# One plan for all engines up to the A products: row numbers and gathers of A and B early on GpSimd, four split blocks

## The chip, the cores and the metric

One Trainium2 chip, all 8 of its cores, each with 4 of the 32 samples of the batch, and no core talks to another. The metric is device microseconds of one execution, taken on the slowest core, as the median of several runs.

## What is computed

Every core gets 4 of the 32 samples of x (128 channels, 2048 positions), adds to x the result of two layers, and gives it back. The reference, cut:

```python
# conditioned grouped convolution, 4 groups of 32 channels, 9 taps
out = conv(x, weight, groups=4, padding=4)
h = out + (c @ c_weight.T)[:, :, None] + bias[None, :, None]      # [n, 128, 2048]
# a dense layer over the 2048 positions, with a mixture of low-rank terms
y = h @ W_base.T + b_base                                         # 2048 x 2048
A, B = lora_A[active], lora_B[active]                             # 4 of 16, rank 8
z = einsum("bth,erh->bter", h, A)
alpha = softmax(log(prior[active] + 1e-12) + (h @ router_W.T + router_b)[active])
return x + y + einsum("bteo,bte->bto", einsum("bter,eor->bteo", z, B) * 2, alpha)
```

## The kernel before, in words

Every float32 operand goes to TensorE as two float16 parts, a high and a low one, with a power-of-two scale taken from the operand's largest column sum. For each operand that means a chain over four engines: ScalarE sums absolute values along the rows (`sum_x`, `sum_w`), VectorE turns the column and takes the maximum (`spread`), TensorE spreads it over the partitions by a product with ones (`bound`, which uses the banks E_ and Z in turn), VectorE takes the inverse and the scale (`take`, `scale`), ScalarE casts the scaled operand to float16 (`high_x`, `high_w`, `high_t`, `high_h`), VectorE makes the remainder (`low_x`, `low_w`, `low_t`, `low_h`). TensorE multiplies high by high, low by high and high by low.

*Convolution.* 16 parts `n` (sample n // 4, group pair n % 4 // 2, half of the positions n % 2), each three runs of 8 pairs of products into a PSUM bank (`conv_part`: high, taps, rest). They are staged by VectorE to `hs` (`stage`) and cast to `h16`. Loads, sums and casts go in nine steps (`STEPS`, L62): parts 0 and 1 alone, then pairs. x lies in a ring of 8 slots (`xf`), so step 5 (parts 8 and 9) can be loaded only when the low parts of steps 0 and 1 are done. The staging adds the context `ctxb`, which needs `bias`, broadcast over the partitions by a transfer.

*Dense layer.* 16 blocks of 128 outputs. A block of W is loaded to one of 4 buffers (`raw`), and scaled and split in halves into `W16` (6 buffers). A unit (`UNITS`, L56) is one block for all four samples (512 columns), or, for the first NSPLIT blocks, for samples 0 and 1 (LOW) in one unit and 2 and 3 (HIGH) in another, so that TensorE can begin before the second half of the convolution is done. With NSPLIT = 5 (L52), units 0 to 4 are LOW, 5 to 9 HIGH, and from unit 10 on blocks are whole. Each unit has 48 products: 32 of high h with high and low W (L1003, L1007), then 16 of low h (L1022). VectorE adds the result to the residual (`leave`, L652).

*Low-rank part.* The four active matrices are gathered. VectorE turns `acti` into row numbers (`ari`, `bri`, L844 to L863); GpSimd gathers A with the router's rows by four indirect transfers into `ARsel` (L397) and B by one into `Bsel` (L399), which lies in the first half of `xf` (L159). VectorE takes the maxima of both (L869, L873), and scale and split follow (ScalarE L516 to L520, VectorE L884 to L892). The A products (`z_products`, L973) are placed between the products of units 7 and 8; their first waits for all of low A (`a_lo`). The softmax follows, `turn` transposes z, and LoRA products (`lora`, L1032) go in after block 5.

*Order.* Nothing is scheduled by a program: the order on each engine and on the DMA queue of SP is written out by hand, as lists of calls with semaphores. `READY`, `SUMMED`, `TAKEN` and `SUMS` (L275 on) number the scale chains, and must fit the lists.

Of the kernel before, what the change touches and what calls it, by code (L numbers as in the profile page):

```python
# [51 lines left out]
NSPLIT = 5  # L52
# [16 lines left out]
def adaln_ffn(nc, xc, xr, tconv, ctx_w, bias, cw, wt, ar, loraB, b_base, active, out):  # L69
    with ExitStack() as ctx:  # L70
# [114 lines left out]
        idx_ready = sem("idx_ready")  # L185
# [115 lines left out]
        def _(sp):  # L301
            def load_x(s):
                a, b = STEPS[s]
                for p in steps_behind(s, XF):

                    sp.wait_ge(x_lo[p], 1)
                t, q = divmod(a, 4)
                sp.dma_start(slots(xf, XF, s), xc[t, q:q + b - a].rearrange("q p c -> p q c")).then_inc(in_x[s], 16)  # L308
# [859 lines left out]
```

## Time and profile before

| | us |
|---|---|
| median of 3 runs | 246.61 (246.51 to 247.28) |
| profiled execution, whole | 245.83 |
| its span on the slowest core, 5 | 244.0 |
| spans of the eight cores | 238.5 to 244.0 |
| TensorE busy (matmul) | 215.4, 88% of the span |
| VectorE, ScalarE, GpSimd busy | 149.5, 110.6, 7.7 |
| transfers | 31.83 MB, mean 130 GB/s |

The span runs from the first to the last instruction of the core. The profile's matmuls are pipelined, so one record of 0.27 us with the next starting 0.11 us later means one product each 0.11 us. In a timeline row the first number is the start, the second the length; the bracket is how long the engine stood idle just before and what released it. The granted clock is the share of full speed (2.4 GHz) that TensorE was given: 1.00 is the full level, 0.50 the half (1.2 GHz), what lies between is a mean of a stretch with both.

### The profile page before, as it was taken

Reading aid. Unit: us, or ns where it says so; the run is one execution under the profiler, and the core shown is the slowest. Engines: PE = TensorE matmul, PEld = TensorE weight load, DVE = VectorE, ACT = ScalarE, POOL = GpSimd, SP = SyncE. Lnnn points to the kernel's source line nnn. Section 1 sums busy time; section 2 is a strip of 40 time slices with the busy share of each in tenths; the row PEclk is TensorE's granted clock in tenths of the full one; section 3 lists DMA queues with packets and bytes.
Section 4 is the critical chain, followed back from the end, with each engine's and each line's share of the span. In section 5 each row is a group of like instructions: output and inputs, shape, how many; then the busy total and the mean of one; then the engine's idle time right before and its main releaser. Section 6 shows DMA issues by size and latency. Waiting matters only on the chain.

```text
span 244.0 us, 4173 instructions; the slowest of 8 cores (238.5 to 244.0 us)
## 1 busy us (share of the span) xinstructions
PE 215.4 (88%) x1622; PEld 144.3 (59%) x1622; DVE 149.5 (61%) x418; ACT 110.6 (45%) x130; POOL 7.7 (3%) x15
## 2 busy tenths in 40 slices
PE   0494899999999940499999999999999999999994
PEld 0484798989988830389854444444444444444584
DVE  4867799999999616731537858495373736523220
ACT  2764799999736000960335618072452703320000
POOL 3000000000000340000000000000000000000000
PEclk9999799999999996579999999999999999999999
DMA  7967999645465351040002347539543110101010
GB/s 168 259 181 202 282 336 329 197 172 175 154 198 167 144 140 26 0 175 0 3 0 73 146 104 229 182 89 383 149 157 132 43 41 4 46 1 43 0 67 22
DMA packets 10516, 31.83 MB, mean 130 GB/s; under 512 B 1376, under 2 KB 2016, under 8 KB 8352
## 3 DMA queue, kind: packets, MB, share of 16 engines
q1 hardware_dynamic: 10256, 30.47, 38.8%
q0 software_dynamic: 240, 1.09, 1.7%
q8 instruction: 13, 0.21, 0.3%
q14 instruction: 7, 0.06, 0.1%
HBM read 27.36 MB, written 4.19 MB: 129 GB/s over the span
## 4 chain that ended last, share of the span: by engine, by line
PE 57%; issue 31%; DMA 5%; DVE 2%; POOL 1%; SPq 1%; POOLq 1%; ACT 1%; DVEq 0%; ACTq 0%
PE Y L1003 18%; PE Y L1007 18%; PE Y L1022 18%; DMA ctx_in<-ctx_w 3%; DMA xf<-loraB,bri 2%; PE C L1032 1%; POOL ARsel L397 1%; PE Z L977 1%; DVE bt L873 1%; POOLq L70 1%; PE Z L979 1%; SPq L308 1%; ACT A L516 0%; DVE A L884 0%; DVE xres L652 0%
## 5 line engine op out<-in xcount | busy, mean ns | idle before, releaser
L1003 PE MATMUL Y<-h,W 128*128 128x256 f16 (+1 forms) x352 | 105.9, 324 | 4.4 <-DVE A L886 4.1
L1007 PE MATMUL Y<-h,W 128*128 128x256 f16 (+1 forms) x352 | 105.7, 323 | 0.0
L1022 PE MATMUL Y<-h,W 128*128 128x256 f16 (+1 forms) x352 | 59.1, 321 | 0.0
L450 ACT ACTIVATE W<-raw,ws 128x1024 f16<-128x1024 f32 x32 | 35.0, 1139 | 49.6 <-DVE ws L558 49.6
L652 DVE SCALAR_TENSOR_TENSOR xres<-Y,yinv,xres 128x128 f32<-128x128 f32 x64 | 18.7, 345 | 57.2 <-PE Y L1022 56.9
L1003 PEld LDWEIGHTS Y<-h,W 128*128 128x128 f16 x352 | 34.7, 99 | 25.5 <-DVE A L886 4.2
L1022 PEld LDWEIGHTS Y<-h,W 128*128 128x128 f16 x352 | 34.2, 98 | 20.7
L1007 PEld LDWEIGHTS Y<-h,W 128*128 128x128 f16 x352 | 34.7, 99 | 19.5
L636 DVE SCALAR_TENSOR_TENSOR W<-raw,ws,W 128x1024 f16<-128x1024 f32 x32 | 39.7, 1279 | 0.3 <-ACT W L450 0.3
L943 PE MATMUL C<-T,xh 128*128 128x128 f16 (+1 forms) x384 | 35.4, 256 | 2.6 <-ACT xh L436 2.6
L943 PEld LDWEIGHTS C<-T,xh 128*128 128x128 f16 x384 | 31.7, 103 | 5.9 <-issue 2.8
L412 ACT ACTIVATE junk<-raw 128x2048 bf16<-128x2048 f32 x16 | 30.3, 1896 | 1.6 <-DMA raw<-wt 1.6
L666 DVE SCALAR_TENSOR_TENSOR xres<-C,linv,xres 128x128 f32<-128x128 f32 x64 | 17.4, 343 | 0.3
L977 PE MATMUL Z<-A,h 128*128 128x72 f16 x64 | 12.6, 215 | 0.0
L926 PE MATMUL Z<-bm,ones 128*128 128x1 bf16 (+1 forms) x7 | 1.2, 174 | 12.4 <-DVE bm L565 9.4
L412 ACT ACTIVATE junk<-xf 128x1032 bf16<-128x1032 f32 (+1 forms) x8 | 8.1, 1009 | 8.8 <-DMA xf<-xc 8.5
L599 DVE SCALAR_TENSOR_TENSOR xh<-xf,xs,xh 128x1032 f16<-128x1032 f32 (+1 forms) x9 | 10.6, 1199 | 2.1 <-ACT xh L436 2.1
L979 PE MATMUL Z<-A,h 128*128 128x36 f16 x64 | 11.8, 193 | 0.0
L457 ACT ACTIVATE xres<-xres,biasT 128x512 f32<-128x512 f32 x16 | 11.1, 710 | 0.5 <-DMA biasT<-b_base 0.5
L440 ACT CAST h<-hs 128x1024 f16<-128x1024 f32 (+1 forms) x9 | 8.4, 940 | 5.5 <-DVE hs L609 5.3
L516 ACT ACTIVATE A<-ARsel,abs_ 128x128 f16<-128x128 f32 x4 | 1.3, 389 | 20.3 <-DVE abu L554 20.3
L609 DVE SCALAR_TENSOR_TENSOR hs<-C,usc,ctxs 128x1024 f32<-128x1024 f32 (+1 forms) x9 | 10.4, 1161 | 0.0
(124 smaller groups left out, 123.8 us busy)
## 6 DMA issues: line engine op xcount, KB each, us to landing
raw<-wt SPq DMA_DIRECT2D x16, 1024.0 KB, 5.6
xres<-xr SPq DMA_DIRECT2D x16, 256.0 KB, 5.8
out<-xres SPq DMA_DIRECT2D x15, 256.0 KB, 3.2
xf<-xc SPq DMA_DIRECT2D x7, 516.0 KB, 8.3
T<-tconv SPq DMA_DIRECT2D x2, 384.0 KB, 8.6
xf<-xc SPq DMA_DIRECT2D x2, 258.0 KB, 5.4
out<-xres SPq DMA_DIRECT2D x2, 128.0 KB, 1.7
cw_sb<-cw SPq DMA_DIRECT2D x1, 144.0 KB, 2.7
```

The source lines that it names most:

```text
L412: nc.scalar.activation(junk[:, 0:n], x, ACT.Abs, accum_out=col).then_inc(x_sum, 1)
L450: nc.scalar.activation(w_half(W16[:, b % WS, 0, :], half), w_half(raw[:, b % RAW, :], half), ACT.Copy, scale=ws[:, b:b + 1]).then_inc(w_hi, 1)
L457: nc.scalar.activation(xres[:, b % NX, :], xres[:, b % NX, :], ACT.Identity, bias=biasT[:, b:b + 1]).then_inc(biased, 1)
L636: nc.vector.scalar_tensor_tensor(out=w_half(W16[:, b % WS, 1, :], half), in0=w_half(raw[:, b % RAW, :], half), scalar=ws[:, b:b + 1], in1= ...
L652: ins = nc.vector.scalar_tensor_tensor(out=xres[:, b % NX, cols], in0=Y[u % 2][:, cols], scalar=yinv[:, b, t:t + 1], in1=xres[:, b % NX, c ...
L666: ins = nc.vector.scalar_tensor_tensor(out=xres[:, b % NX, cols], in0=C[:, b % 3, cols], scalar=linv[:, t:t + 1], in1=xres[:, b % NX, cols ...
L943: mm = nc.tensor.matmul(o[:, lo:hi_, :], x[:, gi, j:j + 2 * P - 1:2], T16[:, wp, g, s * P:s * P + (hi_ - lo) * CG], start=first and gi == ...
L977: nc.tensor.matmul(zb, h16[:, 0, kb, t, :], A16[:, kb, :], start=kb == 0, stop=False)
L979: mz = nc.tensor.matmul(zb[:, 0:ZC], h16[:, 1, kb, t, :], A16[:, kb, 0:ZC], start=False, stop=kb == KB - 1)
L1003: nc.tensor.matmul(o, w0, hh, start=kb == 0, stop=False)
L1007: nc.tensor.matmul(o, w1, hh, start=False, stop=False)
L1022: my = nc.tensor.matmul(o, W16[:, b % WS, 0, kb * P:(kb + 1) * P], hl, start=False, stop=kb == KB - 1)
```

## The change

- NSPLIT is 4: units 0 to 3 are LOW, 4 to 7 HIGH, and from unit 8 on blocks are whole.
- The row numbers are made on GpSimd (`number_rows`, `gather_b`) instead of VectorE, right after the context's columns are spread. VectorE makes only the constant parts (partition numbers, masks, the identity), ahead of its first reduction.
- `Bsel` gets its own buffer.
- B's size is taken as a sum of absolute values on ScalarE (`sum_b`) instead of a maximum on VectorE; `bound_a` takes A's on VectorE. Both stand amid the second half of the convolution, and the tables for Ln and Exp are loaded ahead of need (`log_prior`, `load_exp`).
- The A products go beside units 6 and 7.
- x is laid out so that a load of a pair of parts reads rows of 4128 bytes instead of two of 2064.
- SP loads ctx_in second, taps and x of group pair 0 ahead of bias, W2 ahead of `acti`, and fewer residuals early; the other engines' lists are reordered from the first operand to block 5, and TensorE begins the convolution with parts 0 and 1 instead of 3 and 2.

The diff's core:

```diff
-NSPLIT = 5
+NSPLIT = 4
...
-        Bsel = xf[0:3 * ZR, 0:4, :].rearrange("p a b -> p (a b)")[:, 0:O]
+        Bsel = sb("Bsel", [3 * ZR, O], F32)
...
-                sp.dma_start(slots(xf, XF, s), xc[t, q:q + b - a].rearrange("q p c -> p q c")).then_inc(in_x[s], 16)
+                sp.dma_start(slots(xf, XF, s), xc[t, q // 2, :, q % 2:q % 2 + b - a, :]).then_inc(in_x[s], 16)
...
             sp.dma_start(cw_sb[:, :], cw).then_inc(in_cw, 16)
+            sp.dma_start(ctx_in[:, :], ctx_w).then_inc(in_ctx, 16)
             load_x(2)
             load_x(0)
             load_x(1)
-            sp.dma_start(ctx_in[:, :], ctx_w).then_inc(in_ctx, 16)
+            load_t(0)
+            load_x(3)
+            sp.dma_start(biasb[:, :], bias.partition_broadcast(P)).then_inc(in_bias, 16)
             load_t(1)
             load_x(4)
-            load_t(0)
-            sp.dma_start(biasb[:, :], bias.partition_broadcast(P)).then_inc(in_bias, 16)
-            load_x(3)
+            load_x(5)
             load_x(6)
-            load_x(5)
             load_w(0)
             load_res(0)
             load_w(1)
-            sp.dma_start(biasT[:, :], b_base).then_inc(in_bb, 16)
+            load_w(2)
             sp.dma_start(acti[:, :], active.partition_broadcast(P)).then_inc(in_act, 16)
...
-            pool.wait_ge(idx_ready, 1)
-            for j in range(EA):
-                nc.gpsimd.indirect_dma_start(out=ARsel[:, j, :], out_offset=None, in_=ar,
+            def number_rows():
+
+                pool.wait_ge(in_act, 16)
+                pool.wait_ge(parts_made, 1)
+                link(nc.gpsimd.tensor_copy(actf[:, 0, :], acti[:, :]))
+                link(nc.gpsimd.tensor_scalar(actf[:, 1, :], actf[:, 0, :], 0.0, float(E), ALU.is_lt, ALU.mult))
+                link(nc.gpsimd.tensor_tensor(actf[:, 2, :], actf[:, 0, :], actf[:, 1, :], ALU.add))
+                link(nc.gpsimd.tensor_scalar(actf[:, 3, :], actf[:, 2, :], 0.0, float(E - 1), ALU.max, ALU.min))
+                link(nc.gpsimd.tensor_scalar(arf[:, :], actf[:, 3, :], float(P), pcol[:, 0:1], ALU.mult, ALU.add))
+                link(nc.gpsimd.tensor_copy(ari[:, :], arf[:, :]))
...
+                for j in range(EA):
+                    link(nc.gpsimd.tensor_scalar(brf[:, j + 1:j + 2], actf[:, 3, j:j + 1], pmask[:, j:j + 1], brf[:, j:j + 1], ALU.mult, ALU.add))
+                link(nc.gpsimd.tensor_copy(bri[:, :], brf[:, EA:EA + 1]))
...
+            spread_cond()
+            number_rows()
+            gather_a()
+            gather_b()
...
+            def sum_b():
+                act.wait_ge(in_B, 16)
+                act.wait_ge(x_sum, A_AT["b"])
+                nc.scalar.activation(junk[0:3 * ZR, :], Bsel[:, :], ACT.Abs, accum_out=bt[0:3 * ZR, BA + 2, 0:1]).then_inc(x_sum, 1)
...
             def z_products():
+
+                pe.wait_ge(taken, T_AT[[k for k in SUMMED if B_BANK[k] == "Z"][-1]])
+                pe.wait_ge(a_lo, EA + 1)
```

How the order moves. **GpSimd**, from its last constant on, before (`ari` and `bri` come from VectorE, by `idx_ready`):

```order
L394 COPY condb<-ctx_in 128x512 [waits in_ctx]
L397 DMA ARsel<-ar,ari 128x146 [waits idx_ready]
L397 DMA ARsel<-ar,ari 128x146 x3
L399 DMA xf<-loraB,bri 96x2048
```

and with the change:

```order
L408 COPY condb<-ctx_in 128x512 [waits in_ctx]
L414 CAST actf<-acti 128x4 [waits parts_made,in_act]
L415 TENSOR_SCALAR actf<-actf 128x4 [waits pool_link]
L416 TENSOR_TENSOR actf<-actf 128x4 [waits pool_link]
L417 TENSOR_SCALAR actf<-actf 128x4 [waits pool_link]
L418 TENSOR_SCALAR arf<-actf,pcol 128x4 [waits pool_link]
L419 CAST ari<-arf 128x4 [waits pool_link]
L423 DMA ARsel<-ar,ari 128x146 [waits pool_link]
L423 DMA ARsel<-ar,ari 128x146 x3
L429 TENSOR_SCALAR brf<-actf,pmask,brf 128x1
L430 CAST bri<-brf 128x1 [waits pool_link]
L431 DMA Bsel<-loraB,bri 96x2048 [waits pool_link]
```

Six small operations stand ahead of A's gathers and five (L429 is four of them) ahead of B's; what starts the chain is the landing of `acti`, and no longer VectorE's place in its list.

**ScalarE**, from the casts of W2 (the second group of `W16`) to the second half of W3, before:

```order
L450 ACTIVATE W16<-raw,ws 128x1024 [waits w_scale] x2
L412 ACTIVATE junk,bt<-raw 128x2048 [waits x_sum,in_W0]
L457 ACTIVATE xres<-xres,biasT 128x512 [waits xr_in2]
L436 ACTIVATE xh<-xf,xs 128x1032 [waits conv_done11,conv_done10,x_scale]
L436 ACTIVATE xh<-xf,xs 128x1032 [waits conv_done9,conv_done8,x_scale]
L412 ACTIVATE junk,bt<-raw 128x2048 [waits x_sum,in_W1]
L440 CAST h16<-hs 128x16x64 [waits staged6]
L450 ACTIVATE W16<-raw,ws 128x1024 [waits w_scale] x2
```

and with the change:

```order
L487 ACTIVATE W16<-raw,ws 128x1024 [waits w_scale]
L499 ACTIVATE junk,bt<-Bsel 96x2048 [waits x_sum,in_B]
L473 ACTIVATE xh<-xf,xs 128x1032 [waits conv_done9,conv_done8,x_scale]
L473 ACTIVATE xh<-xf,xs 128x1032 [waits conv_done11,conv_done10,x_scale]
L449 ACTIVATE junk,bt<-raw 128x2048 [waits x_sum,in_W0]
L477 CAST h16<-hs 128x16x64 [waits staged5]
L477 CAST h16<-hs 128x16x64 [waits staged6]
L494 ACTIVATE xres<-xres,biasT 128x512 [waits xr_in2]
L487 ACTIVATE W16<-raw,ws 128x1024 [waits w_scale]
```

The sum of B (L499) stands right behind W2 and ahead of the high parts of x steps 7 and 8, with a wait for B's landing.

## Rows read from the trace of the kernel before

**Rows 1.** The page's slices: TensorE's granted clock in 40 slices of 6.1 us, in tenths.
```profile
PEclk9999799999999996579999999999999999999999
```
**Rows 2.** The waits of TensorE: us in total, times, longest.
```profile
PE Z L926 <- DVE bm L565: 9.4, 2, 8.3
...
PE Y L1003 <- DVE A L886: 4.1, 1, 4.1
```
**Rows 3.** Timeline of TensorE, 86 to 111 us: start, length, [idle before].
```profile
86.19 1.91 PE L1022 MATMUL Y<-h,W 128*128 128x256 f16 x16
96.38 0.19 PE L926 MATMUL Z<-bm,ones 128*128 128x3 bf16 x1 [8.28 <-DVE bm L565]
100.71 0.40 PE L1003 MATMUL Y<-h,W 128*128 128x256 f16 x1 [4.14 <-DVE A L886]
...
110.44 0.27 PE L1003 MATMUL Y<-h,W 128*128 128x256 f16 x1
```
**Rows 4.** Timeline of GpSimd, 9 to 89 us.
```profile
9.23 0.61 POOL L394 COPY condb<-ctx_in 128x512 f32<-128x512 f32 x1 [6.46 <-DMA ctx_in<-ctx_w]
...
82.50 1.15 POOL L397 DMA_INDIRECT ARsel<-ar,ari  x1 [72.67 <-DVE bri L863]
...
87.56 0.92 POOL L399 DMA_INDIRECT xf<-loraB,bri  x1 [0.27 <-issue]
```
**Rows 5.** Timeline of VectorE, 78 to 96 us.
```profile
78.97 0.16 DVE L844 CAST actf<-acti 128x4 f32<-128x4 int32 x1
...
93.44 2.28 DVE L873 TENSOR_REDUCE bt<-xf 96x1 f32<-96x2048 f32 x1 [3.45 <-DMA xf<-loraB,bri]
```
**Rows 6.** Transfers: SP's issue; us from issue to landing by tensor; all landings of xf.
```profile
20.50 0.61 SPq L344 DMA_DIRECT2D acti<-active  x1
...
acti<-active SPq DMA_DIRECT2D x1, 2.0 KB, 11.7
xf<-loraB,bri POOLq DMA_INDIRECT x1, 5.9
...
DMA to landing us min/median/max: 5.0/6.7/14.3
```
**Rows 7.** Stretches: length; busy of TensorE, weight loads, VectorE, ScalarE, GpSimd; clock; DMA.
```profile
25.00:28.00 3.00, 2.90 (x18) 2.31 (x19) 2.94 (x3) 1.51 (x2) 0.00 (x0) 0.50 0.99 303
...
30.50:61.00 30.50, 30.27 (x326) 27.43 (x324) 29.12 (x64) 29.78 (x34) 0.00 (x0) 1.00 0.70 242
...
100.70:107.00 6.30, 6.29 (x66) 5.07 (x67) 5.08 (x5) 6.25 (x7) 0.00 (x0) 0.53 0.44 161
...
110.70:117.80 7.10, 7.10 (x115) 6.48 (x112) 1.05 (x5) 0.00 (x0) 0.00 (x0) 1.00 0.01 2
123.10:241.00 117.90, 117.87 (x606) 58.06 (x603) 61.39 (x190) 40.26 (x44) 0.00 (x0) 1.00 0.30 98
```
**Rows 8.** Timelines of SP, VectorE, ScalarE and TensorE, 5 to 26 us.
```profile
5.78 11.34 SPq L308 DMA_DIRECT2D xf<-xc  x3
...
15.30 0.69 DVE L756 TENSOR_TENSOR ctxb<-Y,biasb 128x512 f32<-128x512 f32 x1 [2.27 <-DMA biasb<-bias]
...
22.76 1.06 ACT L412 ACTIVATE junk<-xf 128x1032 bf16<-128x1032 f32 x1 [3.30 <-DMA xf<-xc]
...
25.10 6.21 PE L943 MATMUL C<-T,xh 128*128 128x256 f16 x56 [2.62 <-ACT xh L436]
```
**Rows 9.** Timeline of ScalarE, 33 to 39 us: a sum of W, casts of x, h, W.
```profile
33.80 1.90 ACT L412 ACTIVATE junk<-raw 128x2048 bf16<-128x2048 f32 x1
...
35.70 1.14 ACT L436 ACTIVATE xh<-xf,xs 128x1032 f16<-128x1032 f32 x1
36.74 1.03 ACT L440 CAST h<-hs 128x1024 f16<-128x1024 f32 x1
37.68 1.15 ACT L450 ACTIVATE W<-raw,ws 128x1024 f16<-128x1024 f32 x1
```
**Rows 10.** Timeline of VectorE, 51 to 55 us: both halves of a block of W.
```profile
51.64 2.47 DVE L636 SCALAR_TENSOR_TENSOR W<-raw,ws,W 128x1024 f16<-128x1024 f32 x2
```

More of the change, by code:

```diff
@@ L369, in _ @@
                 load_res(b + NX)
-            for b in range(12 if NSPLIT == 4 else 13, NOB):
+            for b in range(NSPLIT + 8, NOB):
                 load_w(b)
@@ L399, in _, with link, spread_cond @@
-            nc.gpsimd.indirect_dma_start(out=Bsel, out_offset=None, in_=loraB,
-                                         in_offset=bass.IndirectOffsetOnAxis(ap=bri[0:3 * ZR, 0:1], axis=0)).then_inc(in_B, 16)
+            step = [0]
+            def link(ins):
+                step[0] += 1
+                ins.then_inc(pool_link, 1)
+                pool.wait_ge(pool_link, step[0])
+            def spread_cond():
+                pool.wait_ge(in_ctx, 16)
+                nc.gpsimd.tensor_copy(condb[:, :, :], ctx_in[:, 0:NT].rearrange("p (t o) -> p t o", o=1).to_broadcast([P, NT, P])).then_inc(cond_spread, 1)
@@ L760, in _ @@
+            nc.vector.tensor_copy(brf[:, 0:1], part[:, 2:3])
+            link(nc.vector.tensor_copy(partf[:, 0:1], part[:, 1:2]))
+            for j in range(EA):
+                ins = nc.vector.tensor_scalar(pmask[:, j:j + 1], partf[:, 0:1], float(j), float(RK), ALU.is_equal, ALU.mult)
+            ins.then_inc(parts_made, 1)
             rows_c()
@@ L763, in _ @@
             scale_c()
+            take_q()
             undo_c()
@@ L815, in _ @@
-            low_w(2, 1)
-            scale_x("s3")
-            stage(5)
+            bound_a()
+            low_x(7)
+            low_x(8)
+            spread_ab()
+            leave(1)
+            scale_w(3)
+            scale_h(3)
+            low_h(5)
+            low_w(3, 0)
+            low_h(6)
+            low_w(3, 1)
             spread_w(4)
-            low_x(8)
-            low_x(7)
-            scale_w(3)
+            stage(7)
+            stage(8)
+            leave(2)
             spread_w(5)
-            leave(1)
@@ L896, in _ @@
-            spread_w(NSPLIT + 2)
-            leave(NSPLIT + 3)
-            softmax()
-            for u in range(NSPLIT + 4, 2 * NSPLIT):
-                leave(u)
-            for b in range(NSPLIT, NOB):
+            spread_w(8)
+            leave(6)
+            leave(7)
+            logits()
+            softmax()
+            leave(8)
+            scale_w(6)
+            low_w(6, 0)
+            scale_z()
+            low_w(6, 1)
+            leave(9)
+            scale_w(7)
+            add_lora(0)
@@ L903, in _ @@
+            low_w(7, 0)
+            add_lora(1)
+            low_w(7, 1)
+            add_lora(2)
+            for b in range(NSPLIT + 2, NOB):
                 if b + 2 < NOB:
                     scale_w(b + 2)
-                if b == NSPLIT:
-                    scale_z()
                 for l in LORA_AFTER.get(b - 1, ()):
@@ L1140 @@
     xc = np.stack([x5[:, :, gp * 2:gp * 2 + 2, half * 2 * P:half * 2 * P + XW].reshape(N, P, 2 * XW)
-                   for gp in range(2) for half in range(2)], 1)
+                   for gp in range(2) for half in range(2)], 1).reshape(N, 2, 2, P, 2 * XW).transpose(0, 1, 3, 2, 4)
     shared = {
```

435 lines of the change are left out of this document (225 added, 210 removed).

## The prediction

> **What bounds the kernel now.** I read the page's slices first: TensorE's clock is at the full level except near 27 us and near 98 us [rows 1], and where it is full TensorE is busy nearly all the time (30.3 of 30.5 us from 30.5 on, and all of 123 to 241) [rows 7]. So TensorE's own work bounds the kernel, and only its holes and its half-clock stretches can be won. The list of waits and the timeline name the holes: 8.3 us for VectorE's column maxima of A and B, 4.1 us for VectorE's low part of A, and 2.6 us for ScalarE's high part of x [rows 2, 3, 8]. (What it waits ahead of the first sums is for the first transfers and can't be won by an order.)
>
> TensorE's timeline shows where the first two lie: unit 6 begins its last group at 86.19 us and is through at 87.94 (the record's 1.91 less the 0.16 by which the next would overlap); then one bound product at 96.38, and unit 7 begins at 100.71 [rows 3]. A hole of 12.8 us with 0.2 us of work in it. The timelines of the others say what it is made of [rows 4, 5]: VectorE begins on the row numbers at 78.97, GpSimd is let go by their last, `bri`, and issues the first gather of A at 82.50 and that of B at 87.56, and VectorE starts its maximum of B as it lands, at 93.44 (2.28 us long); scales, casts and low parts follow until 100.7. None of it needs anything of the blocks before: `acti` was issued at 20.50 us and landed 11.7 us later, at 32.2 [rows 6]. It stands late because VectorE's list has it late, and because Bsel lies in the buffers of x, which are free only once x is consumed.
>
> After the hole TensorE runs unit 7, with half of the A products, from 100.71 to 110.44 = 9.7 us, with a granted clock of 0.53 over the first 6.3 us; unit 8, with the other half, takes 7.1 us at full clock [rows 3, 7]. So the hole costs 12.8 us and 2.6 us more behind it: **15.4 us**.
>
> The third hole ends at 25.10 [rows 8]. ScalarE's list has the sum of x step 5 ahead of the high part of step 4; step 5's load stands on SP until the low part of step 1 is done (SP's three x loads take 11.34 us to issue), that waits for `ctxb`, and `ctxb` for the broadcast of bias, 2.27 us, until 15.30 [rows 8]. Behind the hole the clock is at the half level for 3 us (25 to 28) [rows 7]: 1.5 us of TensorE's time.
>
> Between 30.5 and 61 us TensorE is busy 30.3 of 30.5, VectorE 29.1 and ScalarE 29.8 [rows 7]. All three are full, and this is where the change puts the work on A and B.
>
> **The change, part by part.**
>
> *Row numbers and gathers.* GpSimd gets a chain of 11 small operations, six ahead of A's gathers and five between A's and B's. No row shows such an operation on GpSimd: VectorE's cast of the same `acti` took 0.16 us, GpSimd's copy of 512 columns 0.61 [rows 5, 4]. With the step to the next that is 0.2 and 0.7; I take 0.3 each, as 4 columns are nearer to the first. `acti` is issued behind one more block of W, 1.05 MB, 3.5 us at the 303 GB/s of 25 to 28 us [rows 7]; the x loads ahead of it end some 2 us earlier (below), so it lands at 33.7 (32.2 to 36). Six operations: 35.5. Four gathers of A, 5.1 us (82.50 to 87.56): 40.6. Five operations: 42.1. B took 5.9 us from issue to landing in a quiet stretch, and a load of x up to 14.3 in a loaded one [rows 6]; I take 7.4, nearer to the same transfer: **B lands at 49.5**. With all the early ends it is 45.4, with all the late ones 63.1. A's maximum, due on VectorE at about 52.5, waits for nothing.
>
> What waits for B is ScalarE's `sum_b`, and behind it in the list stand the high parts of x 7 and 8, sums and casts. I walk ScalarE's list from high_x(3), which ends at 22.9 (below), with the steps from start to start: a sum of W 1.90, a double x 1.04, a double h 0.94, half a W 1.05 us (its 1.15 less the tenth by which such records overlap) [rows 9], a bias 0.7. `sum_b` is due at 48.5. VectorE needs high_x(7) at 53.5, so B may land at 50.5 before anything slips. Cost at my value: 0; at the late end 63.1 - 50.5 = 12.6 us.
>
> *Three full engines.* VectorE's list from low_x(3) at 22.9 to the second half of W2 has 14 operations of 1.20 (two of them stand in the trace as 2.47 us with 1.27 for the last) [rows 10], 4.8 us of low parts of h, 2.1 of spreads, 3.7 of scales and 0.8 of a leave: 28.2 us, so 51.1; TensorE wants it at 51.5 (four conv steps to 31, four more to 39.2, then units of 48 products at 1.75 us for 16 [rows 3], 5.3 us each). W1's halves come at 44.0 and 45.7 where it wants them at 44.4 and 46.2, the high part of h 8 at 67.4 where it wants it at 68.6. TensorE is just behind the others, by 0.4 to 1.2 us. I charge **1.0 us** for slips (0 to 3). The table loads for Ln and Exp and A's and B's casts now lie near or behind h 8 on ScalarE, in that margin.
>
> On GpSimd beside a busy VectorE the nearest row is the first gather, issued while VectorE worked: 1.15 us against 0.92 for the last, while it idled [rows 4]. The Trainium skill, "SBUF — State Buffer", section "Who interferes with whom", says that a VectorE instruction with two SBUF inputs contends with a GpSimd instruction that reads SBUF, and that the later one waits until the first is over. By that rule the landing of B would be rival 3's, below, and the sum 251 instead of 229; the row agrees with it by 0.2 us only.
>
> *The start.* ctx_in moves to second place, bias has 384 KB less ahead of it, and TensorE begins with steps 0 and 1. I put bias's landing at 13.5 instead of 15.3, so low_x(1) ends at 14.9, where 16.7 let SP issue step 5; it lands near 20.7, its sum takes 1.1 [rows 8] and high_x(3) 1.04: TensorE goes on at **22.9 instead of 25.1, 2.2 us** (0 to 4; the rows of 4 KB can only help). The sum of step 5 still stands ahead of the cast that TensorE waits for, so a hole of 1 to 2 us stays, near 21. Of the 1.5 us that the half clock costs now I give back half, **0.7** (0 to 1.5). VectorE's 11 new small operations at the top, 2 us, lie ahead of x 0's landing: 0 (0 to 0.5).
>
> *Before the A products.* With four split blocks the products go beside units 6 and 7. They need low A, which VectorE's list has at about 74.8; unit 6 starts at 79. No hole: the 15.4 us go whole. The softmax lies under block 4, and the first LoRA products come after block 5, as now.
>
> *Four split blocks instead of five.* A split block is 96 products at 1.75 us for 16, 10.5 us; a whole one, with its sums and LoRA products, 117.9 / 11 = 10.7 [rows 3, 7]: 0.
>
> *From block 5 on* nothing changes: TensorE is full [rows 7]; W8 and the residuals are issued near 81 us and needed past 90.
>
> Sum: -15.4 - 2.2 - 0.7 + 1.0 = **-17.3 us**. The profiled execution took 245.8 (span 244.0): 228.5. The median of the runs, 246.6, is 0.8 above the profiled one: **229.3 us**.
>
> **Rivals.**
> 1. *B's gather is late.* It stands at the end of GpSimd's chain and shares the queues with 1 MB loads; the margin is 1.0 us. For it: 14.3 us for a load of x and 11.7 for the 2 KB of `acti` [rows 6]; against it: 5.9 for B itself. TensorE would wait 3 to 12 us at its last conv steps or at unit 4: 232 to 242, likeliest 236.
> 2. *The early stretch has no room.* ScalarE's added sum of 1.9 us and VectorE's added 2 us come out at TensorE, and the start gains nothing: 15.4 - 3 = 12.4 less, 234. For it: 29.8 of 30.5 us busy. Against: W4's preparation, 4 us on ScalarE and 2.4 on VectorE, is now due only after the A products.
> 3. *GpSimd is held by VectorE.* Each of its 16 instructions (11, four gathers, B's) waits behind one of 1.28 us: 20.5 us later, B lands at 70.0, 19.5 past what is tolerated, with 2.6 of half clock behind the hole: 229.3 + 22.1 = 251.4, slower than before. It decides from a landing of B at about 65 on. For it: 1.15 against 0.92. Against: that is 0.2 an issue, not 1.28.
> 4. *The start gains more.* With x in 4 KB rows the first loads and W0 come sooner and no hole is left at 21: 2 to 3 us less, 226.5.
>
> **Chances.** Forecast 0.60, rival 1 0.14, rival 2 0.13, rival 3 0.03, rival 4 0.10. The range, 225 to 237, leaves out rival 3 and the later half of rival 1. A measurement of this kernel can tell 0.3%, 0.7 us. Faster 0.96, same 0.01 (rival 3 by halves), slower 0.03.
>
> **What would show it.** Right: no hole above 1 us between unit 5 and the A products and a full granted clock there; block 4 starting near 94; TensorE's fifth conv step near 23; `sum_b` beginning between 48 and 50 with a wait under 1 us. Wrong: a wait of ScalarE for Bsel of several us (rival 1; 15 or more is rival 3); many short waits of TensorE for W and h between 38 and 80 that sum above 2 us (rival 2); a hole left before the A products, which would break the main term.

## The result, and the profile after

The changed kernel takes **249.09 us** (248.8 to 249.65 over 4 runs), beside 246.88 us (246.51 to 247.28) for the kernel before: ratio 1.0092, 95% interval 1.0065 to 1.0119. It is 0.9% slower; the forecast was 7% faster. The profiled execution took 248.8 us, span 247.0 on core 3. (In some runs one die is slowed by a lower clock: times and ratios below are of runs without that, and where an experiment has none, the spans of the cores on the other die are given.)

The page of the changed kernel: busy times and slices. Each digit is 6.2 us; PEclk is the granted clock.

```profile
PE 217.4 (88%) x1574; PEld 139.6 (57%) x1574; DVE 145.2 (59%) x409; ACT 112.0 (45%) x133; POOL 17.8 (7%) x25
PE   0397999993399999999972999999999999999995
PEclk9999999999569999999997699999999999999999
```

The hole and half clock near 98 us [rows 1] are gone, and two others have come: one near 63 us, with the granted clock at half behind it, and one near 131. GpSimd, busy for 7.7 us before, is busy for 17.8, most of it between 37 and 55 us. The waits of TensorE put names to the holes:

```profile
PE C L1025 <- ACT xh L473: 10.0, 2, 8.0
PE C L1117 <- DVE xres L733: 6.0, 3, 2.3
PE E_ L1008 <- DVE bm L798: 4.3, 1, 4.3
```

The wait of 8.3 us for the maxima and of 4.1 for low A [rows 2] have gone. In their place stand 8.0 us for ScalarE's high part of x, and 6.0 us in three for VectorE's add to the residual, a name that the list of before does not have.

**First hole.** The timeline of GpSimd, 37 to 55 us:

```profile
37.02 1.12 POOL L414 CAST actf<-acti 128x4 f32<-128x4 int32 x1 [32.87 <-DMA acti<-active]
38.24 0.26 POOL L415 TENSOR_SCALAR actf<-actf 128x4 f32<-128x4 f32 x1
38.58 1.11 POOL L416 TENSOR_TENSOR actf<-actf 128x4 f32<-128x4 f32 x1
39.78 1.09 POOL L417 TENSOR_SCALAR actf<-actf 128x4 f32<-128x4 f32 x1
40.98 1.12 POOL L418 TENSOR_SCALAR arf<-actf,pcol 128x4 f32<-128x4 f32 x1
42.17 0.19 POOL L419 CAST ari<-arf 128x4 int32<-128x4 f32 x1
42.66 2.10 POOL L423 DMA_INDIRECT ARsel<-ar,ari  x1 [0.30 <-POOL ari L419]
...
52.56 1.99 POOL L431 DMA_INDIRECT Bsel<-loraB,bri  x1 [0.28 <-POOL bri L430]
```

and that of VectorE beside it:

```profile
36.81 1.28 DVE L666 SCALAR_TENSOR_TENSOR xh<-xf,xs,xh 128x1032 f16<-128x1032 f32 x1
...
38.36 1.27 DVE L703 SCALAR_TENSOR_TENSOR W<-raw,ws,W 128x1024 f16<-128x1024 f32 x1
39.55 1.22 DVE L682 TENSOR_TENSOR h<-hs,h 128x1024 f16<-128x1024 f32 x1
40.69 1.27 DVE L703 SCALAR_TENSOR_TENSOR W<-raw,ws,W 128x1024 f16<-128x1024 f32 x1
41.88 0.15 DVE L621 TENSOR_SCALAR wi<-E_ 128x1 int32<-128x1 int32 x1
```

Read them by their ends. GpSimd's first operation, on 4 columns, ends at 38.14; VectorE's L666 ended at 38.09. L416 ends at 39.69, L703 at 39.63; L417 at 40.87, L682 at 40.77; L418 at 42.10, the second L703 at 41.96. The two short ones began at 38.24, in front of VectorE's L703, and at 42.17, beside its small operations. Over the eight cores' traces of this kernel, the 36 small operations on GpSimd that took over 0.6 us (0.61 to 1.41) all began while such an instruction of VectorE ran, with two large operands in SBUF; 33 of them ended 0.03 to 0.14 us behind it, and three of L429 by 0.22 or 0.23. The longest of those that began beside VectorE's staging, whose large operand lies in PSUM, took 0.34.

So `acti` lands at 37.02 instead of 33.7, the first six operations and their links take 5.6 us instead of 1.8, the four gathers 6.6 instead of 5.1, the last five operations 3.3 instead of 1.5, and B takes 10.0 from issue to landing instead of 7.4: 3.3 + 3.8 + 1.5 + 1.8 + 2.6 = 13.0 us later than forecast. Of the 5.6 that the small operations add, about 4.7 lie in the five that were held, an estimate from their rows less the 0.19 to 0.27 that the same lines take elsewhere. ScalarE and TensorE pay:

```profile
50.44 1.13 ACT L487 ACTIVATE W<-raw,ws 128x1024 f16<-128x1024 f32 x1
62.55 1.91 ACT L499 ACTIVATE junk<-Bsel 96x2048 bf16<-96x2048 f32 x1 [10.97 <-DMA Bsel<-loraB,bri]
...
64.46 2.19 ACT L473 ACTIVATE xh<-xf,xs 128x1032 f16<-128x1032 f32 x2
```

```profile
55.88 1.91 PE L1107 MATMUL Y<-h,W 128*128 128x256 f16 x16
65.74 1.44 PE L1025 MATMUL C<-T,xh 128*128 128x256 f16 x8 [7.95 <-ACT xh L473]
```

Behind the hole the 8 products take 1.44 us, where 8 took 0.83 near 20 us: the half level, as the slices show.

**Second hole.** TensorE at block 5's end, and what VectorE does there:

```profile
124.02 3.62 PE L1107 MATMUL Y<-h,W 128*128 128x512 f16 x16
127.48 0.81 PE L1117 MATMUL C<-zT,B 96*128 96x512 f16 x3
128.13 0.17 PE L1008 MATMUL E_<-bm,ones 128*128 128x1 bf16 x1
130.57 0.39 PE L1117 MATMUL C<-zT,B 96*128 96x512 f16 x1 [2.28 <-DVE xres L733]
132.82 0.39 PE L1117 MATMUL C<-zT,B 96*128 96x512 f16 x1 [1.85 <-DVE xres L733]
135.05 0.61 PE L1117 MATMUL C<-zT,B 96*128 96x512 f16 x1 [1.84 <-DVE xres L733]
```

```profile
129.39 1.12 DVE L733 SCALAR_TENSOR_TENSOR xres<-C,linv,xres 128x128 f32<-128x128 f32 x4
130.44 1.28 DVE L703 SCALAR_TENSOR_TENSOR W<-raw,ws,W 128x1024 f16<-128x1024 f32 x1
131.64 1.12 DVE L733 SCALAR_TENSOR_TENSOR xres<-C,linv,xres 128x128 f32<-128x128 f32 x4
```

LoRA products lie in three banks (`C[:, b % 3, :]`; `lora` waits for `l_free` from the fourth on). The fourth can start only when VectorE has added the first, which it does behind `leave`, and between the next ones it has the halves of W7. The order of TensorE there, in the kernel before

```
703 L1022 MATMUL Y<-h,W 128x512 x16
704 L1032 MATMUL C<-zT,B 128x512 x3
705 L1003 MATMUL Y<-h,W 128x512
...
738 L1022 MATMUL Y<-h,W 128x512 x16
739 L1032 MATMUL C<-zT,B 128x512 x3
```

and with the change:

```
669 L1107 MATMUL Y<-h,W 128x512 x16
670 L1117 MATMUL C<-zT,B 128x512 x3
671 L1008 MATMUL E_<-bm,ones 128x1
672 L1117 MATMUL C<-zT,B 128x512 x3
673 L1088 MATMUL Y<-h,W 128x512
```

`LORA_AFTER` counts from NSPLIT, and NSPLIT is one less; the first three products stay behind block 5, and the change's plan puts those numbered NSPLIT + 1 right behind them. Three stretches, from block 5 on (TensorE's busy time, then the others', clock, transfers):

```profile
117.00:127.60 10.60, 10.60 (x56) 4.94 (x53) 5.68 (x19) 2.77 (x3) 0.00 (x0) 1.00 0.25 80
127.60:148.20 20.60, 14.63 (x58) 5.97 (x56) 13.58 (x41) 8.77 (x9) 0.00 (x0) 0.83 0.47 146
148.20:159.00 10.80, 10.80 (x53) 4.91 (x51) 6.68 (x20) 5.31 (x6) 0.00 (x0) 1.00 0.37 109
```

The second is block 6 with the LoRA products ahead of it. It takes 20.6 us, 6.0 of it waits. The granted clock stays at 1.00 until 133 us, falls after the second of the three waits, and is back at 140:

```profile
133.00:136.00 3.00, 1.16 (x4) 0.45 (x4) 1.99 (x5) 0.27 (x2) 0.00 (x0) 0.52 0.50 111
136.00:140.00 4.00, 4.00 (x12) 1.41 (x11) 0.78 (x5) 0.51 (x1) 0.00 (x0) 0.51 0.18 53
140.00:148.20 8.20, 8.20 (x39) 3.73 (x38) 5.71 (x17) 4.18 (x5) 0.00 (x0) 1.00 0.76 244
```

The 5.2 us of work done at the half level cost some 2.6 (an estimate, half of it). From block 4's end to the last product the kernel before needs 118.1 us (122.9 to 241.0), this one 126.9 (117.0 to 243.9).

**The start.** No gain. On the slowest core:

```profile
22.93 1.06 ACT L449 ACTIVATE junk<-xf 128x1032 bf16<-128x1032 f32 x1 [3.86 <-DMA xf<-xc]
```

```profile
25.28 4.12 PE L1025 MATMUL C<-T,xh 128*128 128x256 f16 x48 [2.02 <-ACT xh L473]
```

The fifth conv step (the fifth part in TensorE's order, part 4) goes on at 25.28; it was 25.10 [rows 8], and 22.9 was forecast.

### The profile page after: what moved, and what is told of

Same layout as the page of the kernel before. It is cut to its first block, busy times and chain, and to the rows that moved or that the text cites. A ratio compares the mean times of both kernels' runs of the same rounds, so it can differ in the third digit from the quotient of the medians.

```text
span 247.0 us, 4085 instructions; the slowest of 8 cores (239.8 to 247.0 us)
## 1 busy us (share of the span) xinstructions
PE 217.4 (88%) x1574; PEld 139.6 (57%) x1574; DVE 145.2 (59%) x409; ACT 112.0 (45%) x133; POOL 17.8 (7%) x25
## 3 DMA queue, kind: packets, MB, share of 16 engines
q0 software_dynamic: 240, 1.09, 1.7%
## 4 chain that ended last, share of the span: by engine, by line
PE 69%; DMA 14%; POOL 5%; SPq 3%; DVE 3%; issue 2%; ACT 1%; DVEq 0%; POOLq 0%; ACTq 0%
PE Y L1088 21%; PE Y L1092 21%; PE Y L1107 20%; DMA acti<-active 6%; PE C L1025 4%; DMA biasb<-bias 4%; DMA Bsel<-loraB,bri 4%; POOL ARsel L423 2%; SPq L315 2%; PE C L1117 1%; DVE xres L733 1%; PE Z L1062 1%; SPq L325 1%; SPq L320 1%; DVE xres L719 1%
## 5 line engine op out<-in xcount | busy, mean ns | idle before, releaser
L1088 PE MATMUL Y<-h,W 128*128 128x512 f16 (+1 forms) x336 | 105.0, 332 | 0.2 <-DVE W L703 0.2
L1092 PE MATMUL Y<-h,W 128*128 128x512 f16 (+1 forms) x336 | 104.9, 332 | 0.0
L1107 PE MATMUL Y<-h,W 128*128 128x512 f16 (+1 forms) x336 | 58.9, 328 | 0.0
L1025 PE MATMUL C<-T,xh 128*128 128x128 f16 (+1 forms) x384 | 37.4, 265 | 10.5 <-ACT xh L473 10.0
L1088 PEld LDWEIGHTS Y<-h,W 128*128 128x128 f16 x336 | 33.1, 98 | 23.7 <-issue 2.0
L1092 PEld LDWEIGHTS Y<-h,W 128*128 128x128 f16 x336 | 33.1, 98 | 21.7 <-issue 1.3
L1107 PEld LDWEIGHTS Y<-h,W 128*128 128x128 f16 x336 | 32.5, 98 | 22.2
L1025 PEld LDWEIGHTS C<-T,xh 128*128 128x128 f16 x384 | 32.7, 106 | 15.3 <-issue 10.4
L703 DVE SCALAR_TENSOR_TENSOR W<-raw,ws,W 128x1024 f16<-128x1024 f32 x32 | 40.2, 1280 | 1.8 <-ACT W L487 1.7
L733 DVE SCALAR_TENSOR_TENSOR xres<-C,linv,xres 128x128 f32<-128x128 f32 x64 | 17.8, 344 | 1.9 <-ACT xres L494 1.5
L666 DVE SCALAR_TENSOR_TENSOR xh<-xf,xs,xh 128x1032 f16<-128x1032 f32 (+1 forms) x9 | 10.3, 1167 | 11.3 <-ACT xh L473 11.3
L494 ACT ACTIVATE xres<-xres,biasT 128x512 f32<-128x512 f32 x16 | 11.1, 707 | 0.0
L1117 PE MATMUL C<-zT,B 96*128 96x512 f16 x16 | 5.8, 395 | 6.0 <-DVE xres L733 6.0
L1008 PE MATMUL E_<-bm,ones 128*128 128x1 bf16 (+2 forms) x19 | 3.3, 174 | 8.5 <-DVE bm L798 4.3
L1062 PE MATMUL Z<-A,h 128*128 128x72 f16 x64 | 10.7, 193 | 0.0
L1064 PE MATMUL Z<-A,h 128*128 128x36 f16 x64 | 10.7, 179 | 0.0
L682 DVE TENSOR_TENSOR h<-hs,h 128x1024 f16<-128x1024 f32 (+1 forms) x9 | 9.8, 1100 | 0.1
```

What stands on the lines that cost most here:

```text
L494: nc.scalar.activation(xres[:, b % NX, :], xres[:, b % NX, :], ACT.Identity, bias=biasT[:, b:b + 1]).then_inc(biased, 1)
L703: nc.vector.scalar_tensor_tensor(out=w_half(W16[:, b % WS, 1, :], half), in0=w_half(raw[:, b % RAW, :], half), scalar=ws[:, b:b + 1], in1= ...
L733: ins = nc.vector.scalar_tensor_tensor(out=xres[:, b % NX, cols], in0=C[:, b % 3, cols], scalar=linv[:, t:t + 1], in1=xres[:, b % NX, cols ...
L1025: mm = nc.tensor.matmul(o[:, lo:hi_, :], x[:, gi, j:j + 2 * P - 1:2], T16[:, wp, g, s * P:s * P + (hi_ - lo) * CG], start=first and gi == ...
L1062: nc.tensor.matmul(zb, h16[:, 0, kb, t, :], A16[:, kb, :], start=kb == 0, stop=False)
L1064: mz = nc.tensor.matmul(zb[:, 0:ZC], h16[:, 1, kb, t, :], A16[:, kb, 0:ZC], start=False, stop=kb == KB - 1)
```

## The experiments

Three questions: is the second hole the LoRA products' place; is the first one GpSimd's chain, and if so for being late or for being held by VectorE; and why did the start gain nothing?

**e1: LoRA products 3 to 5 a block later.**

```diff
-        LORA_AFTER = {NSPLIT: (0, 1, 2), NSPLIT + 1: (3, 4, 5), NSPLIT + 2: (6, 7) if NSPLIT == 4 else (6, 7, 8)}
-        if NSPLIT == 4:
-            LORA_AFTER[7] = (8,)
+        LORA_AFTER = {NSPLIT: (0, 1, 2), NSPLIT + 2: (3, 4, 5), NSPLIT + 3: (6, 7, 8)}
...
             bound("w7")
-            for l in LORA_AFTER[NSPLIT + 1]:
-                lora(l)
```

> The changed kernel, with LoRA products 3 to 5 after block 6 and 6 to 8 after block 7, as before the change. Theory: the changed kernel puts them right behind products 0 to 2, where each waits for VectorE to empty a PSUM bank; that costs its 6.0 us of waits and about 1.7 us of half clock behind them: 241 us, no wait of TensorE on a LoRA product. Rival: VectorE is what is full after block 5, and its additions come out later: 247 to 249.

238.55 us (238.04 to 239.19), ratio to the kernel before 0.9704 (0.9664 to 0.9744): 10.5 us less than the changed kernel, 9.6 by the two ratios to the kernel before (each experiment ran beside its own runs of that kernel), and more than the theory's 241. The waits for `xres` are gone, and from block 4's end it takes 118.1 us again (116.1 to 234.2). The wait for x's high part is still 10.5, 8.0 at its longest. Blocks 6 and 7, with three LoRA products each:

```profile
126.70:137.80 11.10, 11.10 (x55) 5.04 (x53) 9.61 (x26) 7.50 (x8) 0.00 (x0) 1.00 0.34 99
137.80:148.80 11.00, 11.00 (x53) 5.01 (x52) 8.39 (x28) 6.45 (x7) 0.00 (x0) 1.00 0.58 187
```

Against 20.6 and 10.8 that is 9.3 us: 6.0 of waits and 3.3 of longer work, most of it the half clock behind them. This part is shown. With it alone undone the kernel is faster than before by 3%.

**e2 and e3: acti ahead of W0**, alone and with e1's edit.

```diff
             load_x(6)
+            sp.dma_start(acti[:, :], active.partition_broadcast(P)).then_inc(in_act, 16)
             load_w(0)
...
-            sp.dma_start(acti[:, :], active.partition_broadcast(P)).then_inc(in_act, 16)
```

> The changed kernel, with acti's load issued ahead of W0 instead of behind W2. Theory (B's landing is what opens the 8.0 us hole): acti lands some 6 us sooner, near 31, B near 56 instead of 62, ScalarE's wait for it falls from 11 to 5 us, TensorE's hole to 2 to 3 us: 241 to 244. Rival (the hole is high_x(7)'s for another reason, full engines): hole and time stay, 248 to 249.

> Both edits of e1 and e2. Theory: the two costs lie one behind the other and add up: 234 to 237. Rival: they share something, above 239.

e2 gave no undisturbed run (263.95 median); the die at full clock has spans of 236.0 to 243.8, where the changed kernel's cores have 239.8 to 247.0. e3 took 235.24 us (234.29 to 236.25), ratio 0.9572 (0.9517 to 0.9627), 3.3 less than e1 and inside its theory's 234 to 237. On the core shown `acti` lands at 24.8 and ScalarE waits for B no more (on one other, core 6, still 3.1 us); TensorE's waits are now

```profile
PE Y L1086 <- DVE W L701: 5.0, 1, 5.0
...
PE C L1023 <- ACT xh L471: 1.2, 1, 1.2
```

The 8.0 for x's high part went, and 5.0 for W came: half of the gain is given back. ScalarE waits 5.7 us there for `biasT`, a load of 8 KB that is issued behind the next two x loads and W3.

**e8 and g1: the row numbers without GpSimd's chain**, `acti` where the change has it; e8 with e1's edit, g1 without. The numbers are constants, so what `acti` says is left out of the computation.

```diff
-                link(nc.gpsimd.tensor_copy(actf[:, 0, :], acti[:, :]))
...
+            nc.gpsimd.iota(ari[:, :], [[P, EA]], base=0, channel_multiplier=1).then_inc(iotas, 1)
+            nc.vector.tensor_scalar(bri[:, :], part[:, 0:1], 4 * RK - 1, None, ALU.bitwise_and).then_inc(parts_made, 1)
```

> As e1 (LoRA products back), acti's load still behind W2 and awaited, but the row numbers are constants made at the start, so that GpSimd issues only the gathers after acti lands. (It leaves out the use of acti; the rows are those of matrices 0 to 3.) Theory: GpSimd's 11 small operations cost what the trace of e1 shows, 4.9 us ahead of A and 3.3 ahead of B; B lands 8 us sooner, near 54, TensorE's hole shrinks from 8.0 to 1 to 2 us: 6 us and some half clock less than e1, 230 to 233. Rival (the gather itself waits on the loaded transfer queues until W3 and W4 are through): B lands 3 us sooner or less, 235 to 239.

> The change with one edit: the row numbers are constants made by an iota and a bitwise and, so GpSimd's eleven small operations are gone (acti is still loaded and waited for, but its values are left out of the computation); LoRA products stand as the change has them. With the LoRA products moved as well this took 6.2 us off (238.55 to 232.35). Theory (the two losses are separate: the late B at 62.5 us, the LoRA products without VectorE's cover behind block 5): 249.1 - 6 = 243, within 1.5, and TensorE's waits for xres of about 6 us stay. Rival (they are coupled: what is won before block 5 is lost behind it since W7 and the residuals are no sooner there): 246 or more, with new waits behind block 5.

e8 took 232.35 us (232.27 to 233.0), ratio 0.9441 (0.9388 to 0.9495), 6.2 less than e1, as its theory had it. `acti` lands as late as ever, but B is issued 5.7 us behind it, not 15.5:

```profile
36.46 1.15 POOL L417 DMA_INDIRECT ARsel<-ar,ari  x1 [32.01 <-DMA acti<-active]
...
42.15 0.92 POOL L422 DMA_INDIRECT Bsel<-loraB,bri  x1 [0.30 <-issue]
```

So most of what B's lateness costs is the chain of 11 operations; with `acti` as late as it is, ScalarE still waits 4.1 us for `Bsel`, which lands 13.3 us behind its issue here, and TensorE's waits for x's high part are 2.7 in sum. e8 takes the chain away whole; it does not part what the operations take by themselves from what holding them adds. For g1 no undisturbed run came; its undisturbed die has spans of 234.5 to 240.5, 6.5 below the changed kernel at the slowest, with the 6.1 us of waits for `xres` all there. So the waits for `xres` do not depend on when B lands, and each of the two losses is there without the other.

**d1: six of the small operations made three times over**, on e1's kernel.

```diff
-                link(nc.gpsimd.tensor_copy(actf[:, 0, :], acti[:, :]))
...
+                for _ in range(3):
+                    link(nc.gpsimd.tensor_copy(actf[:, 0, :], acti[:, :]))
...
```

> The kernel with only the LoRA products moved (238.55), with GpSimd's six small operations ahead of A's gathers made three times over (the same values again): twelve more, at the same place. Theory (each that begins while VectorE runs an instruction with two inputs from SBUF ends with it, 1.1 us instead of 0.2; about three in four do): the twelve take 8 to 12 us, ScalarE's wait for Bsel grows from 7 to 11 us to 15 to 20, and the time is 246 to 250. Rival (an operation and its semaphore take 0.3 us, and the long ones were the queue's doing): 3.6 us more, 241 to 242.

240.32 us (240.11 to 241.12), 0.9755 (0.9733 to 0.9778). **Both were wrong on the time**, and the theory on ScalarE's wait for `Bsel` too: 10.7 to 12.5 us, not 15 to 20. On core 7, of the twelve more:

```profile
39.46 1.25 POOL L414 TENSOR_SCALAR actf<-actf 128x4 f32<-128x4 f32 x1
...
45.03 0.24 POOL L414 TENSOR_SCALAR actf<-actf 128x4 f32<-128x4 f32 x1
```

The same line, L414, takes 1.25 and 0.24 us, so the operation is short and it is held up; but only four of the twelve were held, since from 44.5 on VectorE is in its small operations. They took 7.3 us (39.19 to 46.51). Over the cores the issue of B moved by 5.5 us on average (48.8 to 54.3) and its landing by 2.8 (58.3 to 61.1): from issue to landing it took 6.7 us instead of 9.4. Of that, 0.5 is the issue itself (0.96 us, where e1 has up to 1.99); what shortened the rest isn't shown. The time followed by 1.8, or 1.3 by the ratios, whose intervals touch. A delay put into this chain is paid in part only.

**e5 and g2: acti ahead of x step 5**, where SP stands waiting for the low part of step 1 anyway; g2 also has bias ahead of the first x. Both have e1's edit.

```diff
+            sp.dma_start(acti[:, :], active.partition_broadcast(P)).then_inc(in_act, 16)
             load_x(5)
             load_x(6)
...
-            sp.dma_start(acti[:, :], active.partition_broadcast(P)).then_inc(in_act, 16)
```

> The change with LoRA products 3 to 5 one block later, and the load of acti ahead of x step 5, where SP stands waiting for the low part of step 1, instead of behind W2. Theory (in the kernel with acti ahead of W0, W0 came later by what the small broadcast takes, 5.0 us of TensorE's waits for W; in SP's wait it delays nothing): acti lands by 25, B by 46, no wait for W above 2 us, 232 to 234. Rival (the broadcast's packets hold up whatever stands behind them, here x step 5 and 6): 235.5 as with acti ahead of W0, with the wait at x or again at W.

> The one before, with the broadcast of bias moved from behind x 3 to second place, directly behind cw. Theory (my start term was wrong since bias, not ctx_in, is what ctxb waits for, and it lands no sooner behind the same loads; x 0 itself comes 1 us later in the change): ctxb by 12.5 instead of 15.5, low part of x 1 and so the issue of x step 5 about 2 us sooner, the fifth conv step at 23.3 or below, 1 to 2 us less than the one before. Rival A (VectorE is held by x 0's landing and its own list, so ctxb's place doesn't matter): fifth conv step at 25, same time. Rival B (the broadcast ahead of the x loads delays them all by a microsecond): same or 1 us slower.

e5 took **232.33 us** (231.68 to 232.73), ratio 0.9408 (0.9383 to 0.9432), inside its theory's 232 to 234 and at the level of e8, with nothing left out. `acti` lands at 18.05 us on the core shown, while VectorE stages and does small operations:

```profile
18.05 0.19 POOL L412 CAST actf<-acti 128x4 f32<-128x4 int32 x1 [14.09 <-DMA acti<-active]
18.34 0.26 POOL L413 TENSOR_SCALAR actf<-actf 128x4 f32<-128x4 f32 x1
18.68 0.20 POOL L414 TENSOR_TENSOR actf<-actf 128x4 f32<-128x4 f32 x1
```

B is issued at 29.19, 11.1 us behind `acti` where the changed kernel has 15.5, and nobody waits for it on any core; most of the gain is in `acti`'s landing 19 us sooner. W is waited for 0.5 us only (up to 2.2 on other cores). What is left on this core is the start, 3.5 us for `xh`.

g2 took 236.63 us, 0.9595 (0.9573 to 0.9617), 4 more than e5: bias ahead of x makes the first x sum later (its wait on TensorE goes from 4.5 to 6.7 us). It also shows what `ctxb` waits for. In g2 `ctxb` begins 1.64 or 1.65 us behind the first conv product on every core, so bias no longer counts. In the changed kernel it is about so on four cores (0, 2, 5, 6), 12.68 and 14.32 on core 0. On the other four bias still comes later, and `ctxb` begins 2.4 to 2.7 us behind the product, at 15.76 on core 3 with 0.99 of waiting for it.

**e10 and e12: ctx_in back behind the first three x loads**, on e11's kernel (below) and on e5's.

> The kernel with LoRA products later, acti and biasT ahead of W0 (234.5 to 235.4), with ctx_in issued behind the first three x loads, as in the kernel before, instead of ahead of them. Theory (ctx_in, 128 rows of its own ahead of x 2 and x 0, is what delays the first x by 1 us against the kernel before): VectorE's maximum of x 0 back to 6.8 to 8.2 us by core and 0.5 to 1 us less time. Rival (it is the rows of the x loads or chance; with 2 KB rows it stayed at 7.9 to 9.4): x 0 unchanged, same time within 0.3%.

> The kernel with LoRA products later and acti ahead of x step 5 (232.64), with ctx_in behind the first three x loads, as in the kernel before. Theory (ctx_in in second place is what keeps the start from gaining; with acti and biasT ahead of W0 this took the first conv product from 12.0 to 13.1 us to 11.9 to 14.0, so nothing): same within 0.7 us. Rival (it frees the first x load): the maximum of x 0 at 6.8 to 8.2 us, ctxb 0.5 to 1 us sooner, 231.5 to 232.

234.98 us (232.97 to 236.46), 0.9537 (0.9498 to 0.9577), no better than e11; and 231.6 (230.48 to 231.8), 0.9396 (0.9372 to 0.942), whose interval overlaps that of e5. ctx_in's place does count for the first x: VectorE's maximum of x 0 begins at 7.83 us on average over the cores in e12 and at 8.87 in e5 (7.84 in e10, 8.71 in e11), and `ctxb` 0.8 us sooner (0.6 in e10). In the kernel before it begins at 7.58, in the changed one at 8.73. So e10's theory was right on the cause of the later x 0, and e12's rival was the nearer one on x 0 and `ctxb`; but TensorE still waits up to 2.5 us at the fifth conv step, and what it gives in time is within the noise. e12 is the fastest kernel measured, 6% below the kernel before.

**e6 and e7: the cast that the fifth conv step needs ahead of the sum of x step 5**, on e3's and on e5's kernel. It is that of parts 4 and 5, x step 3 as the code counts from 0; the prediction and e7's text call it step 4.

```diff
-            sum_x(5)
             high_x(3)
+            sum_x(5)
```

> As e3, and ScalarE casts x step 3 ahead of the sum of step 5. Theory: TensorE's wait of 2.0 us near 23 goes and its fifth conv step starts near 22.5 instead of 25.3; 2 us less than e3 if B no longer holds ScalarE, nothing less if B's landing still sets conv part 13 (then B's wait is 2 us longer). Rival for the start: the low parts or staging on VectorE are late there too, and the wait changes its name.

> The kernel with LoRA products later and acti ahead of x step 5 (232.64), with ScalarE's cast of x step 4 ahead of its sum of x step 5, which waits for a load. Theory (the hole of 2 to 2.8 us at the fifth conv step, on five of its cores, is that order): hole gone or under 0.7, 1 to 2 us less, 230.6 to 231.6. Rival (the sum's late end then holds the fifth and sixth scale, as in the run with acti ahead of W0, where the wait changed its name): a wait for a bound or for x's next high part in its place, 232.6 within 0.7.

234.55 and 235.56 us, and 233.57 (230.7 to 234.1; 0.9442, 0.9397 to 0.9487): no gain either time, though the sum ahead of the cast is what TensorE waits for in the trace. On all of e7's cores the hole at the fifth step is gone, on four a wait of 1.3 to 2.6 us for a later scale's `bm` has come near 32, and on the slowest, core 2, one more of 2.8 us for x's high part at 41. The rival was right both times.

**e9 and e11: biasT ahead of W0 on e3's kernel; e9 also with x in rows of 2 KB.**

> As e3, and biasT's load ahead of W0 as well. Theory: in e3 ScalarE waits 5.7 us for biasT, which the gather of B has now in front of it, and that comes out as TensorE's wait of 5.0 us for low W; both go: 229 to 231. Rival: W's own loads are what is late, the wait moves to them, 233 to 236.

> As e11, with x in rows of 2 KB as before the change. Theory (the start gained nothing because loads of x land later in the new order, not because of row length): same as e11 within 1 us. Rival A (4 KB rows are slower in landing the first steps): x 0 lands 1 to 2 us sooner and the time falls by 1 to 2. Rival B (4 KB rows help the queues): 1 to 3 us more than e11.

e11's undisturbed runs took 234.48 and 235.35 us: ScalarE's wait for `biasT` went and TensorE's did not (3.0 for W, 1.8 for `bm`, 1.4 for `xh`), so its rival was right. e9 took 233.71 (232.17 to 234.83), 0.9457 (0.938 to 0.9533), and its x 0 maximum begins at 7.9 to 9.4 us by core, as in e11 (8.1 to 9.3): the row length decides neither.

**f1: the kernel before, with only the row numbers early (on VectorE, behind the first leave) and Bsel in its own buffer.**

```diff
-        Bsel = xf[0:3 * ZR, 0:4, :].rearrange("p a b -> p (a b)")[:, 0:O]
+        Bsel = sb("Bsel", [3 * ZR, O], F32)[:, :]
...
             leave(0)
+            dve.wait_ge(in_act, 16)
...
             spread_w(3)
```

> The kernel before with one part alone: row numbers made on VectorE behind the first leave (near 50 us instead of 79), Bsel in a buffer of its own, all else in the old order. Theory: A and B are there when VectorE asks, so the 8.3 us wait loses the 5.3 and 3.4 us for the gathers and what is left is the two maxima, the casts and low parts after unit 6: some 9 us and 2 us of half clock less, 235 to 238. Rival (the full stretch takes the 3 us of row numbers out of TensorE): 238 to 241.

241.88 us (241.59 to 242.57), ratio 0.9814 (0.9743 to 0.9884), above both guesses. The 8.3 us wait is gone, but

```profile
PE Y L1002 <- DVE A L885: 4.3, 1, 4.3
...
PE Y L1002 <- DVE W L636: 2.9, 2, 2.7
```

The wait for low A stays, as the maxima, scales and casts still stand late in the lists, and a wait for W comes. By the ratio the early gather alone gives 4.6 us (2.9 to 6.3), about a third of what the main term holds; the rest came only with the new lists of the other engines, of which no run takes one alone.

## Why the prediction was wrong

Take the end of block 4 on the slowest core: 122.9 us before. The forecast meant 105.6; the changed kernel has 117.0. And from there to the last product: 118.1 forecast, 126.9 measured.

- **"From block 5 on nothing changes": failed, 8.8 us** on the slowest core, 7.9 to 9.3 over the eight, and 10.5 in e1's time (9.6 by the ratios). This is the step that turned the sign: a term put at nothing from a row that shows the old order. The prediction's "the first LoRA products come after block 5, as now" is true of the first three and passes over the three right behind them, which the order of TensorE showed: L1117 twice, with one product between. No rival had it either.
- **GpSimd's "I take 0.3 each": failed.** The chain from the landing of `acti` to the issue of B took 15.5 us, not 8.4; with `acti` 3.3 and the transfer 2.6 later, B landed at 62.55, not 49.5, 11.0 past the point where ScalarE was free for it. `acti`'s part of it comes from the start: on the four cores without the start's hole it lands at 32.8 or 32.9, sooner than forecast, and on the four with it at 36.9 to 37.5, since SP, standing in its x loads until 18.0 on core 3, issues it only at 21.2 to 21.6. Without the chain the end of block 4 lies at 109.4 (e8), so it cost 7.6 us there, 6.2 in e8 against e1.
- **The rivals.** Rival 1 had the shape (B late by its place, 232 to 242) and a wait up to 12 us, and fits e1's 238.55. Rival 3 had the cause, at 0.03: small operations of GpSimd held until VectorE's instruction ends, 1.09 to 1.30 us beside 0.19 to 0.34 on core 3. The Trainium skill, "SBUF — State Buffer", section "Who interferes with whom", says that a VectorE instruction with two SBUF inputs contends with a GpSimd instruction that reads SBUF; the trace agrees, by the ends read above. But only five of the 11 small operations were held there, so the chain took 7.1 us more and not 20.5. I had weighed the rule against a gather's 1.15 and 0.92 us [rows 4], and the issue of a gather is a poor stand-in for a small operation, though even gathers took up to 2.10 here. By itself rival 3's cause would not have made the kernel slower than before (e1).
- **The start, -2.2 - 0.7: failed, 0 measured.** Bias was forecast to land at 13.5. It lands at 12.3 to 13.2 on four cores of the changed kernel, where `ctxb` is then bound to the first conv product, and at 15.3 to 15.7 on the other four (1, 3, 4 and 7), no sooner than the 13.9 to 15.7 of the kernel before. Those four have the start's hole, 1.8 to 2.4 us, and are the four slowest, 245.5 to 247.0 us beside 239.8 to 243.2; the metric is that of the slowest. The forecast also put nothing for ctx_in ahead of x: x 0 came 1.1 us later on average, and e10 and e12 give 0.9 to 1.0 of it back. Why bias lands later on some cores stays open.
- **The main term, -15.4, with 1.0 of slips: right in mechanism, and in size to 2 us.** No hole is left before the A products. On cores with a start's hole of 1.1 us or less, block 4's end went from 118.1 on average (cores 0, 2 and 4 before) to 105.6 in e5 (cores 1, 2, 5 and 7) and 104.0 in e12 (cores 1, 3 and 6): 12.5 and 14.1 us, where the two terms make 14.4. On e5's cores W is waited for up to 2.2 us.
- **"Four split blocks: 0" held:** block 4, whole now, takes 10.5 us (106.5 to 117.0), as a split one was priced, and e1, e5 and e8 need 118.0 to 118.1 us behind it, as before.

In sum, at the slowest core's last product: forecast 223.7, plus 2.9 (start) + 7.6 (B) + 8.8 (LoRA) + 0.9 that I can't place = 243.9, as measured. With the two losses undone, e5 and e12 stand 14.4 and 14.6 us below the kernel before, where 17.3 was forecast; the difference is about the 2.9 of the start, which no run won back.

## What to carry to other kernels

When a plan is rewritten, walk every engine's new order to the end of the kernel and ask of each product which bank it needs and who frees it: three more LoRA products in three full banks cost more than the whole gain at the start was thought to be. Here a chain of tiny operations on GpSimd had its price from what VectorE did beside it, so look for a stretch where VectorE stages from PSUM or does small work, and for a place for its input's load where the queue waits anyway (e5). Moving a load or a cast ahead of another gave back part of the gain or all of it as a wait by another name (e3, e6, e7, e11, g2). And when the metric is the slowest core, read a term of the forecast on all cores: here one group gained what was forecast of bias, and the other set the time.

## What the runs showed of the hardware

- An operation of 1 or 4 columns on GpSimd took 0.18 to 0.38 us beside an idle VectorE, its small operations or its staging from PSUM, and 0.6 to 1.4, mostly 1.0 to 1.3, when it began while VectorE worked on two large operands in SBUF; in the changed kernel it then ended 0.03 to 0.23 us behind VectorE's instruction. Two that began within 0.01 us of it took 0.19 and 0.20. The issue of an indirect gather took 0.92 to 0.96 us at its shortest and up to 2.10.
- A broadcast of 2 KB took 13.9 to 15.9 us from issue to landing behind three blocks of W (the changed kernel's cores), 9.8 to 13.6 behind two (the kernel before), 6.0 to 8.4 ahead of them (e3), and 8.9 to 12.0 where it was issued at 6 to 8 us behind loads of x (e5): its size says nothing of when it lands.
- The same program has cores whose first conv product starts up to 1.4 us apart (11.84 to 13.24 us in the changed kernel), and on which the same broadcast of 64 KB lands 3.4 us apart (12.3 to 15.7).
